# Attention units in any order on each engine: waits moved to each unit, order tables new

### Which function is being tuned?

```python
h = adaln(x, cond)                     # layer norm, gain and shift from cond
q, k, v = heads(h @ Wq), heads(h @ Wk), heads(h @ Wv)
a = softmax(q @ k.T * DH ** -0.5)      # 16 heads
x = x + merge(a @ v) @ Wo + bo
h = adaln(x, cond)
x = x + attention(h, context) @ Wo2 + bo2
h = adaln(x, cond)
x = x + gelu(h @ W1 + b1) @ W2 + b2    # layer 1: (h @ Wu) * gelu(h @ Wg)
```

### What was edited?

Waits that stood at the first unit of a group stand at each unit, and "all read" is the latest of all units' products, not that of the last unit. The four order tables are new; the operations in them are the same, but for the matmuls of zeros (179 before, 176 after, besides eight at the start).

```diff
+def made_all(op, st):
+    return max(n for (name, _), n in PRODUCTS.items() if name[0] == op and name[1] == LETTERS[st.index])
...
                 i = u // a_group
-                if u % a_group == 0:
-                    q = name_of("q", st, i, tok)
-                    found = [name_of("k", st, i, t) for t in range(TT)] if st.kind == "self" else [name_of("K", st, i)]
-                    for name in [q, *found]:
-                        if st.rope:
-                            wait_turned(pe, name)
-                        else:
-                            wait_taken(pe, name)
+                q = name_of("q", st, i, tok)
+                found = [name_of("k", st, i, t) for t in range(TT)] if st.kind == "self" else [name_of("K", st, i)]
+                for name in [q, *found]:
+                    if st.rope:
+                        wait_turned(pe, name)
+                    else:
+                        wait_taken(pe, name)
...
             def weigh_values(st, j, tok):
-                if j == 0 or j == 2 and st.big:
-                    i = j // 2
-                    for v in [name_of("V", st, i)] if st.kind == "cross" else [name_of("v", st, i, t) for t in range(TT)]:
-                        wait_taken(pe, v)
+                i = j // 2 if st.big else 0
+                for v in [name_of("V", st, i)] if st.kind == "cross" else [name_of("v", st, i, t) for t in range(TT)]:
+                    wait_taken(pe, v)
...
             def high_values(name):
-                    act.wait_ge(product_made, made(name_of("W", STAGES[st.index - 3], 3, 1)))
+                    act.wait_ge(product_made, made_all("W", STAGES[st.index - 3]))
...
             def wait_keys_read(engine, st):
-                    name, k = scores_at(STAGES[st.index - 3], STAGES[st.index - 3].units - 1, 1)
-                    engine.wait_ge(product_made, made(name, k))
+                    engine.wait_ge(product_made, made_all("S", STAGES[st.index - 3]))
...
             def place_keys(st, h):
-                    name, k = scores_at(STAGES[st.index - 3], STAGES[st.index - 3].units - 1, 1)
-                    dve.wait_ge(product_made, made(name, k))
+                    dve.wait_ge(product_made, made_all("S", STAGES[st.index - 3]))
```

Of TensorE's table, stage d and stage g from their hidden rows to their first output words (line breaks moved; between the marks nothing is left out):

```diff
 PE_TEXT
-... Hd0012 Hd0150 Z610 kd013 kd004 qd000 kd105 qd011 Sd0023 Sd2040 qd105 vd001 Td002 Z602 kd114 Td103 vd105 Td201
-Sd4004 vd113 vd012 qd115 Td304 Td401 Sd6003 Td502 Wd005 Wd104 Rd005 Sd0110 Td604 Td703 Z602 Wd202 Rd103 Td011 Wd304
-Td115 Sd2103 Sd4121 Rd204 Od00 ...
+... Hd0043 Oc11 Oc21 Oc31 vd100 qd001 vd002 qd103 Hd0145 kd100 kd001 qd013 kd114 qd115 vd110 Sd6012 Sd4043 kd015
+vd010 Td601 Z605 Td705 Sd0024 Td403 Td500 Z602 Sd2054 Wd301 Td000 Td102 Rd301 Z602 Wd203 Sd2140 Wd002 Rd205 Td203
+Td301 Rd002 Td214 Sd0153 Od00 ...
-... Z706 kg013 qg010 kg004 qg002 vg005 vg013 Z610 Sg004 Z604 Sg102 Z606 Sg200 Tg005 Tg103 Sg304 Tg202 Sg400 Z602
-Tg305 Sg504 Tg400 Z604 Sg602 Wg004 Tg503 Z603 Sg705 Sg013 Wg202 Tg600 Sg115 Wg104 Tg702 Sg213 Tg011 Sg314 Tg115
-Sg410 Wg302 Tg213 Sg511 Tg314 Wg015 Rg000 Sg612 Tg413 Sg711 Tg514 Wg115 Tg610 Og00 Tg712 Wg213 Z705 Wg315 Hh0014
-Rg012 Z606 qh000 Og01 ...
+... kg005 qg000 vg003 qg011 kg012 vg015 Z616 Sg010 Sg113 Sg001 Z605 Tg012 Sg105 Tg110 Sg213 Tg001 Tg105 Z602 Sg313
+Sg410 Wg001 Z606 Wg015 Tg210 Sg512 Z603 Tg311 Sg615 Tg413 Sg710 Tg514 Sg402 Wg111 Tg615 Sg503 Tg710 Wg211 Tg402
+Sg204 Tg505 Wg313 Sg300 Sg601 Tg204 Sg705 Rg013 Tg300 Wg202 Og01 Tg603 Tg701 Z604 Wg104 Hh0125 Z605 Wg300 qh013 ...
```

More of the change, by code:

```diff
@@ L100 @@
 PE_TEXT = """
[L101 to L125, removed]
@@ L126 @@
-Wk011 Wk312 Wk215 Rk003 Rk010 Z602 Ok00 Ok01 Hl0012 Hl0145 Z605 fl003 fl110 fl011 fl102 Ol00 Ol10 Ol01 Ol11 Ol21
-Ol31 Ol20 Ol30
+Z616 va010 qa001 ka012 ka003 xa004 qa105 ya000 ka101 ya013 qa014 xa102 ka115 ya100 Sa0013 va112 ya115 xa013 va104
+qa110 Sa4021 Ta005 Ta103 xa110 Z602 va005 Sa2010 Ta402 Ta504 Z606 Sa6032 Wa001 Ta205 Ta300 Sa2131 Ra002 Wa204 Z607
+Ta601 Ta705 Sa4123 Wa104 Ta210 Oa00 Z712 Ra205 Ta312 Wa301 Ta410 Ra104 Ra301 Ta513 Wa112 Sa0154 Oa10 Ra110 Oa20
+Sa6121 Oa30 Wa213 Ta014 Ta110 Ta615 Nb002 Ra213 Wa014 Kb100 Ra012 Ta714 Kb001 Hb0035 Oa01 Wa312 Oa11 zb004 Ra311
@@ new lines @@
+qb002 Oa21 zb103 Oa31 qb105 Vb100 xb001 xb102 Vb005 Hb0141 Z603 Sb002 Sb100 Sb203 qb015 qb111 Tb004 Sb302 Tb100
+xb015 Tb203 xb111 Tb305 Wb002 Wb104 Sb110 Rb001 Sb012 Rb104 Wb203 Sb315 Rb203 Tb110 Wb304 Ob00 Sb211 Ob10 Rb304
+Wb115 Tb010 Ob20 Rb112 Tb313 Tb211 Wb015 Ob30 Rb010 Wb214 Z704 Ob01 Rb212 Ob11 Wb315 Ob21 Hc0010 Rb314 Ke003 Ob31
+fc002 Ke105 Ve004 Hc0101 fc103 Oc00 Ve102 fc110 Oc10 fc011 Oc20 Oc30 Z708 Oc01 Hd0043 Oc11 Oc21 Oc31 vd100 qd001
+vd002 qd103 Hd0145 kd100 kd001 qd013 kd114 qd115 vd110 Sd6012 Sd4043 kd015 vd010 Td601 Z605 Td705 Sd0024 Td403 Td500
@@ new lines @@
+Z602 Sd2054 Wd301 Td000 Td102 Rd301 Z602 Wd203 Sd2140 Wd002 Rd205 Td203 Td301 Rd002 Td214 Sd0153 Od00 Wd102 Td311
+Td010 Rd105 Sd6124 Wd111 Ch000 Od10 Td115 Sd4134 Od20 Rd111 Wd010 Od30 Td615 Rd012 Td710 Td414 Td513 Od01 He0021
+Od11 Vh005 Kh004 Wd213 Wd310 qe001 Rd312 Rd213 qe100 Se101 Se002 Od21 Od31 Te103 Se200 Se301 Te002 We103 Z603 Re103
+He0112 We003 Te200 Re003 qe011 We202 Te300 qe113 Se012 Se111 Oe00 Re200 Se213 We302 Oe10 Te011 Te112 Se310 Te213
+Oe20 We011 Re302 We110 We213 Re011 Oe30 Re112 Te310 Re213 Oe01 We311 Oe11 Hf0002 Re311 Oe21 Oe31 gf003 uf005 Hf0110
@@ new lines @@
+gf102 uf103 gf010 gf111 uf012 uf115 Of00 Of10 Of20 Of01 Of30 Of11 Of21 Of31 Hg0003 Hg0112 kg005 qg000 vg003 qg011
+kg012 vg015 Z616 Sg010 Sg113 Sg001 Z605 Tg012 Sg105 Tg110 Sg213 Tg001 Tg105 Z602 Sg313 Sg410 Wg001 Z606 Wg015 Tg210
+Sg512 Z603 Tg311 Sg615 Tg413 Sg710 Tg514 Sg402 Wg111 Tg615 Sg503 Tg710 Wg211 Tg402 Sg204 Tg505 Wg313 Sg300 Sg601
+Tg204 Sg705 Rg013 Tg300 Wg202 Og01 Tg603 Tg701 Z604 Wg104 Hh0125 Z605 Wg300 qh013 Rg004 Z603 Sh011 Sh212 Og00 Sh115
+Th010 Sh313 Th214 Th111 Hh0025 Wh214 Th313 Wh111 qh004 Wh312 Wh015 Sh301 Sh003 Rh010 Sh104 Th302 Sh205 Th001 Oh01
@@ new lines @@
+Wh303 Vk000 Th102 Th204 Wh001 Kk005 Hi0131 Wh102 Wh204 Rh002 fi114 Oh00 fi011 Z704 Hi0030 Z710 Oi01 fi102 fi004 Oi11
+Oi21 Oi31 Oi00 Oi10 Oi20 Oi30 Hj0110 Hj0032 qj014 kj010 vj011 kj002 qj003 vj004 Z609 Sj010 Sj111 Sj002 Z605 Tj013
+Sj104 Tj110 Tj001 Sj212 Sj313 Tj104 Sj411 Z609 Wj003 Wj011 Tj214 Tj312 Sj510 Sj613 Tj411 Wj114 Z602 Tj512 Sj711
+Sj400 Tj614 Sj505 Wj213 Tj712 Sj601 Tj403 Sj700 Tj504 Wj315 Tj602 Sj201 Tj703 Wj200 Sj304 Rj012 Tj205 Wj301 Oj01
+Tj303 Z607 Wj100 Hk0125 Rj004 Z605 Oj00 qk011 Z705 Sk113 Sk010 Hk0042 Sk315 Z602 Tk111 Sk213 qk002 Tk014 Wk110 Sk201
@@ L128 @@
+Tk312 Sk305 Tk210 Sk003 Wk014 Tk201 Wk312 Tk305 Sk104 Wk202 Tk001 Wk213 Tk100 Rk014 Wk002 Wk303 Wk101 Ok01 Rk005
+Z604 Ok00 Hl0104 Hl0023 fl011 fl115 fl000 fl104 Ol01 Ol11 Ol00 Ol10 Ol21 Ol31 Ol20 Ol30
 """
 ACT_TEXT = """
-c6 xa00 c7 ya00 c8 ya01 c10 va00 c11 ya10 va10 c12 xa10 va01 ya11 c13 va11 Ea00 Ea10 Ea20 Ea30 Ta00 Ta20 xa01 Ta10
-Ea50 Ea40 Ta30 xa11 c14 Ea70 Ta50 Ea60 Ta40 c15 Ea11 Ta60 Ta70 Ea01 Ra20 Ra00 Ra10 c16 Ea21 Ea31 Ta01 c17 Ta11 Ta21
-Ea41 Ta31 Ea51 Ta41 Ra30 c18 Ta51 Ea61 Ea71 Ra01 Ta61 Ta71 Ra11 c19 c20 c21 Ra21 Nb00 Aa00 Ra31 Hb00 c25 zb00 c26
@@ L134 @@
[L134 to L148, removed]
+va01 c6 c7 xa00 c8 ya00 ya01 c10 xa10 c11 ya10 Ea10 c12 va11 ya11 Ea00 c13 xa01 va10 Ta00 Ta10 Ea50 Ea40 xa11 va00
@@ new lines @@
+Ta40 Ta50 Ea20 Ea30 Ea60 Ea70 Ta20 Ta30 Ra00 c14 Ea31 Ea21 c15 Ta70 c16 Ta60 Ta21 c17 c18 Ea41 c19 Ra20 Ta31 Ea51
+Ra10 Ta41 c20 Ra30 Ta51 c21 Ra11 Ea11 Ea01 Ea61 Ta01 Ta11 Ta61 Ra21 Nb00 Ea71 c25 Ra01 Aa00 Ta71 c26 Hb00 Ra31 c27
+zb00 zb10 c28 Vb10 Aa01 xb00 xb10 Vb00 Hb01 Eb00 Eb10 Tb00 Eb20 Tb10 Eb30 xb01 Tb20 Tb30 xb11 c29 Rb00 Rb10 Eb11 c30
+Eb31 Tb11 Rb20 Eb01 Eb21 tgelu Tb01 Rb30 Rb11 c31 Tb21 c32 Rb01 c33 Tb31 c34 Rb21 c35 Ab00 c36 Rb31 Hc00 c37 Ke00
+fc00 Ab01 Hc01 Ve00 fc10 c38 fc11 c39 fc01 texp c40 Ve10 Ac00 c41 Hd00 c42 Ke10 c43 vd10 c44 qd00 Ac01 c45 qd10 Hd01
@@ new lines @@
+kd10 c46 kd00 vd00 qd01 kd11 qd11 vd11 Ed60 kd01 vd01 Ed70 Ed40 Ed50 Td70 Td60 Ed10 Td50 Td40 Ed00 c50 Td00 Ed30
+Td10 Ed20 Rd30 c51 Rd20 Ed21 Td20 Rd00 Td30 Ed31 c52 Ed01 Td21 Td31 Td01 Rd10 c53 Ed11 Ed71 Ch00 Td11 c54 Ed61 Ed51
+Ed41 Rd01 Rd11 Td61 Td41 Ad00 Td51 Td71 He00 qe00 Rd31 Rd21 qe10 Ee10 Ee00 Te10 Te00 Ee30 Ad01 Re10 Ee20 He01 Te20
+Re00 qe01 Te30 qe11 Ee01 Re20 Ee11 Ee21 Te01 Te11 Te21 Ee31 tgelu Re30 Re01 Re11 Te31 Re21 Vh00 Ae00 Re31 Hf00 gf00
+Hf01 gf10 uf00 Ae01 gf01 uf10 c55 gf11 texp c56 uf01 c57 uf11 c58 Af00 Hg00 Af01 Hg01 kg00 qg00 vg00 qg01 c62 vg01
@@ new lines @@
+kg01 Eg01 Eg11 Eg00 Tg01 Tg11 Eg10 Tg00 Eg21 Tg10 Eg41 Tg21 Eg31 Kh00 Tg31 Eg51 Tg41 Eg61 Tg51 Eg71 Eg40 Tg61 Tg71
+Eg50 Tg40 Tg50 Eg20 Eg30 Tg20 Rg01 Eg60 Eg70 Tg30 Tg60 Tg70 Ag01 Hh01 qh01 Rg00 Eh01 Eh21 Eh11 Th21 Eh31 Th11 Hh00
+Th31 Th01 Ag00 qh00 c63 c64 Eh30 Eh00 Rh01 Th30 Th00 Eh10 Eh20 ttanh c65 Th10 Th20 Ah01 Hi01 Vk00 Rh00 fi11 Ah00
+fi01 Hi00 fi10 fi00 texp c66 c67 c68 Ai01 c69 Hj01 Ai00 Hj00 qj01 kj01 vj01 kj00 qj00 vj00 Ej01 Ej11 Ej00 Tj01 Tj11
```

(46 more changed lines are left out.)

5 lines of the change are left out of this document (4 added, 1 removed).

### What does the profiler show before the change?

One profiled execution on the slowest core, in us unless ns is written; L12 is line 12 of the kernel. 1 busy time (PEld: TensorE's weight loads), 2 busy tenths in 40 slices (PEclk: granted clock), 3 DMA queues, 4 the chain that ended last, 5 costly groups with the idle time before them and its releaser, 6 DMA issues. The chain is left out here.

```text
span 459.0 us, 11318 instructions; the slowest of 8 cores (451.3 to 459.0 us)
## 1 busy us (share of the span) xinstructions
PE 382.9 (83%) x4233; PEld 275.9 (60%) x4233; DVE 332.2 (72%) x808; ACT 294.2 (64%) x729; POOL 170.3 (37%) x116
## 2 busy tenths in 40 slices
...
GB/s 147 270 228 85 41 276 97 94 185 189 89 140 216 105 217 161 159 134 2 2 1 1 47 95 229 1 1 1 94 1 1 0 1 3 1 1 1 4 0 24
DMA packets 11781, 38.41 MB, mean 84 GB/s; under 512 B 1303, under 2 KB 2768, under 8 KB 11728
## 3 DMA queue, kind: packets, MB, share of 16 engines
...
## 5 line engine op out<-in xcount | busy, mean ns | idle before, releaser
L1036 ACT ACTIVATE probs<-bank,neg_max 128x256 f32<-128x256 f32 (+1 forms) x256 | 82.7, 410 | 33.7 <-DVE neg_max L1316 32.2
L1522 POOL TENSOR_TENSOR rstd<-var_eps,minus_half 128x1 f32<-128x1 f32 x24 | 13.1, 549 | 162.0 <-DVE var_eps L1141 160.8
L790 PE MATMUL bank<-ident,probs 128*128 128x128 f32 (+1 forms) x384 | 59.2, 281 | 11.1 <-ACT probs L1036 6.7
L1129 DVE TENSOR_TENSOR turned<-bank,turned 128x512 f16<-128x512 f32 (+1 forms) x96 | 63.9, 681 | 5.2 <-ACT turned L1047 4.8
L1047 ACT CAST turned<-bank 128x512 f16<-128x512 f32 (+1 forms) x96 | 54.9, 596 | 14.6 <-PE bank L790 9.8
L1316 DVE TENSOR_REDUCE neg_max<-bank 128x2 f32<-128x512 f32 (+1 forms) x96 | 56.8, 613 | 9.6 <-PE bank L572 8.4
L790 PEld LDWEIGHTS bank<-ident,probs 128*128 128x128 f32 (+1 forms) x384 | 42.4, 144 | 26.2 <-ACT probs L1036 16.6
L648 PE MATMUL bank<-zeros 128*128 128x512 f16 x187 | 53.8, 420 | 0.0
L1500 POOL TENSOR_TENSOR ff_w<-staging,ff_w 128x1024 f16<-128x1024 f32 x18 | 38.3, 2128 | 34.7 <-ACT ff_w L903 33.7
L1500 POOL TENSOR_TENSOR cross_w<-staging,cross_w 128x1024 f16<-128x1024 f32 (+1 forms) x21 | 43.7, 2083 | 19.8 <-ACT cross_w L903 19.1
L1500 POOL TENSOR_TENSOR self_w<-staging,self_w 128x1024 f16<-128x1024 f32 x18 | 38.3, 2130 | 33.9 <-ACT self_w L903 33.2
(11 more groups left out here) (204 smaller groups left out, 1197.5 us busy)
## 6 DMA issues: line engine op xcount, KB each, us to landing
...
```

The lines of the kernel that those rows point to most:

```text
L790: last = nc.tensor.transpose(bank(name)[0:n, i * P:(i + 1) * P], probs[:, ring, i * n:(i + 1) * n], ident[:])
L1036: last = nc.scalar.activation(probs[:, n % PROBS, r * w:(r + 1) * w], bank(name, k)[:, r * w:(r + 1) * w], ACT.Exp, bias=neg_max[:, n % 4, ...
L1129: return nc.vector.tensor_tensor(o, src, high, ALU.subtract)
L1522: nc.gpsimd.tensor_tensor(rstd[:, tok:tok + 1], var_eps[:, tok:tok + 1], minus_half[:, 0:1], ALU.pow).then_inc(rstd_made, 1)
```

### What were the times without the change?

| | |
|---|---|
| three timed runs | 460.63, 472.16, 472.48 us |
| profiled execution: own time | 460.95 us |
| profiled execution: span | 459.0 us (451.3 to 459.0 over the cores) |
| PE busy | 382.9 us (83%) |
| DVE busy | 332.2 us (72%) |
| ACT busy | 294.2 us (64%) |
| POOL busy | 170.3 us (37%) |
| DMA | 38.41 MB, mean 84 GB/s |
| chain that ended last | PE 17%, DVE 10%, ACT 6%, issue 4%, POOL 1% of the span |

### What happened to the run time?

New time over old: 0.9467, so faster.

| | before | after |
|---|---|---|
| timed runs, median (lowest to highest) | 466.69 us (460.63 to 472.48, 4 runs) | 436.72 us (434.51 to 437.46, 4 runs) |
| profiled execution: own time, span | 460.95, 459.0 us | 434.51, 432.5 us |
| PE busy | 382.9 us (83%) | 374.5 us (87%) |
| DVE busy | 332.2 us (72%) | 323.7 us (75%) |
| ACT busy | 294.2 us (64%) | 296.5 us (69%) |

The ratio of after to before is 0.9467, 95% interval 0.9404 to 0.9529: faster by 5.3%, about 25 us of 461.

A forecast was written before the change was run, and what follows sets the result against it. The bound was taken to differ by stretch: VectorE at 80 to 120 and 280 to 320 us, dependencies at 400 to 440. From 460.95 us, 6 + 3 - 2 = 7 us saved gave 454 us, range 444 to 466.

The forecast's parts named there:

- the waits added at each unit: Waits at every unit, for counts mostly reached long before, except where a table now puts a unit early: almost no cost.
- I expect a third back, 6 us: On TensorE, unit order shortens waits for split transposes (8.7 us), probabilities (6.7) and divided heads (3.0), 18.4 us together, by 6.
- Of 19.2 us I count 3 back: At borders between stages, TensorE's 8 waits for normalised rows, 19.2 us, shrink by 3 us.
- Most filler covers waiting, so I count nothing.: On TensorE, filler falls by three matmuls of 420 ns, 1.3 us, but no gain is counted for it.
- the sum: The forecast's total for the whole kernel: 6 + 3 - 2 = 7 us gained.
- that out of stages g and j: Half 1 finishes well before half 0, so the next stage's work on half 1 can fill half 0's tail.
- Against this stands about 2 us: A loss of about 2 us in stages whose new interleaving makes a ring buffer or bank come free later.
- VectorE was said to bound the kernel at 80 to 120 us: VectorE is busy 37.24 of 40 us there with unchanged work, so another order of units gives little.
- The rival: In stages d, g, j the half needed first ends later: three borders add 12 us, 473 us; slower by over 2%: 0.07.

### Why was the prediction wrong: the borders between stages carried the gain?

The prediction was 454 us with a range of 444 to 466; measured were 436.72 us, ratio 0.9467, about 25 us less than the kernel before. The direction held, the size did not.

The main cause is the overlap at the borders between stages. The new tables let one half of the tokens finish a stage early, so that the other half's last heads and output products run on TensorE while the first half's normalised and hidden rows for the next stage are prepared. TensorE's time without work fell from 116 to 96 us, 17.6 of these 20 us ahead of the hidden rows' transposes and of the projections behind them. With that overlap cut out of the changed kernel it took 470.45 us, 34 us more; the same cut in the kernel before cost 17 us. The difference, 17 us (13 to 21 by the intervals), is put down to the borders. Besides, TensorE's useful matmuls, the same in number, took 329 us instead of 337, at a granted clock of 0.967 instead of 0.947; how much of this comes with the shorter holes was not measured apart.

Point by point:

- That the waits added at each unit should cost almost nothing held nearly: the new waits with the old tables took 461.83 us, 0.3% more than before.
- "I expect a third back, 6 us", of the 18.4 us in which TensorE waited for split transposes, probabilities and divided heads. These waits fell to 11.6 us, by 6.8 us, near the number, but the time was not earned so. With filler counted, TensorE was without useful work ahead of these matmuls for 34 us in both kernels: filler there rose from 9.4 to 16.1 us while idle time fell. The free order of units itself is worth about 5 us: with units renumbered to ascend the kernel took 441.23 us, its time without work was 97 instead of 96 us, and its granted clock was lower, 0.953 instead of 0.967. That the term came near its size is luck.
- "Of 19.2 us I count 3 back", at the borders. This is the step that failed. It was mis-sized twice. The wait for normalised rows itself fell by 6.8 us, not 3. And it is only the first half of a border's chain: behind the transposes TensorE must wait again until the hidden rows are split. The kernel before shows only 0.6 us of idle time for that wait, because filler ran there.
- "Most filler covers waiting, so I count nothing." The premise was right and the conclusion wrong, and this is the second half of the step that failed: time covered by filler can be filled with work too. Ahead of the hidden rows' transposes and projections filler took 19.3 us before and 8.0 after, 11.3 us, which the sum had put at nothing. Idle time and filler together, 17.6 us came back there where 3 were counted. At the border from e to f, 2.49 us of idle time and 2.23 us of zeros were both gone after. The total of filler, 53.8 to 46.7 us, does not show this: its matmuls were moved rather than dropped, and most of the 7.1 us is that fewer of them ran at half the clock.
- Of overlap only that out of stages g and j was named, where half 1 now ends first. At the borders behind them, into h and k, the time without work ahead of transposes and projections went from 0.7 to 1.1 us and from 1.9 to 0.1 us, as the kernel before overlapped there already. It fell most at the borders into d (by 6.2 us), f (4.6) and g (3.2).
- "Against this stands about 2 us" for ring buffers and banks that come free later. No run measured this term apart. The nearest figure is the time without work ahead of the value products, which rose by 5.4 us, and ahead of the probabilities' transposes it fell by 5.1 us.
- VectorE was said to bound the kernel at 80 to 120 us, so that order gives little there. Stage b, most of which lies there, became 4.3 us shorter, but its time without work on TensorE fell by only 1.1 us. The other 3.2 us are useful matmuls that now run outside its marks, so the reason given is not refuted. That VectorE's own new order within its busy time helped is not shown.
- The clock was left out of the sum. Granted clock rose from 0.947 to 0.967. With the borders cut, the hole of 2.46 us from e to f was followed by products at 0.51 of the clock, which is the 1.2 GHz level of 2.4 GHz, on seven of eight cores; on the eighth it stayed at 1.00. 65 matmuls of zeros put into the holes of seven borders brought 9 us back with no less time without work. So, as an estimate, a border's hole costs its own length and then some 1.3 us more in slow products (9 us over the seven borders). The Trainium skill, "TensorE: Matmul & The Clock Gate", section "What's actually happening", says that the gate follows how busy TensorE has been recently; the trace of these stretches agrees, 0.93 in the stretch of the hole, 0.51 behind it and 1.00 with filler in it.
- The rival, that halves in flight together lengthen the borders to 473 us, did not come, but a cost of this kind exists. Two borders moved by hand in the kernel before, where VectorE and GpSimd did not finish the early half in time, made it slower: 467.93 us, with a hole of 4.13 us.

What stays open: with the borders cut in both kernels, 1.6% (about 7 us) remains between them. About 5 us may be the free order of units. But the cut left the early layer norm in place, and TensorE was still without work ahead of transposes and projections for 9 us less in the changed kernel (49 against 58 us), so the remainder may be the borders' too; no run separates them. The cut itself took 9 us more than the whole gain, so it costs something of its own, and the 17 us are an estimate. The matmuls of zeros also stand at other places in the new tables, and what their places alone bring through the clock was not tested. And the overlap was shown by taking it away; an attempt to add it to the kernel before at two borders failed, so that it is sufficient alone isn't shown.
